# Adding x of the first unit on TensorE through an identity instead of on VectorE

**Trace summary.** One profiled execution on the slowest core, in us unless ns is written; L12 is line 12 of the kernel. 1 busy time (PEld: TensorE's weight loads), 2 busy tenths in 40 slices (PEclk: granted clock), 3 DMA queues, 4 the chain that ended last, 5 costly groups with the idle time before them and its releaser, 6 DMA issues.

```text
span 258.0 us, 4749 instructions; the slowest of 8 cores (255.4 to 258.0 us)
## 1 busy us (share of the span) xinstructions
PE 242.2 (94%) x1657; PEld 148.5 (58%) x1657; DVE 205.4 (80%) x478; ACT 113.4 (44%) x248; POOL 71.1 (28%) x112
## 2 busy tenths in 40 slices
PE   8688889999999999999999999999999999999970
PEld 3464557789975445544554544545677677667630
DVE  3589999999899995469998996389985654967784
ACT  2675844524013420074235424134434649457842
POOL 5145030270002200031020413033445124416465
PEclk9999999999999999999999999999999999999997
DMA  5999980054040157060054753201164200477202
GB/s 97 228 247 199 237 258 4 1 144 86 21 163 3 30 106 171 1 122 0 8 87 81 87 118 73 104 4 26 46 26 89 84 0 0 117 99 95 83 0 81
DMA packets 45149, 22.11 MB, mean 86 GB/s; under 512 B 29252, under 2 KB 42822, under 8 KB 45126
## 3 DMA queue, kind: packets, MB, share of 16 engines
q1 hardware_dynamic: 45126, 21.81, 39.0%
HBM read 12.86 MB, written 2.13 MB: 58 GB/s over the span
## 4 chain that ended last, share of the span: by engine, by line
PE 65%; DVE 13%; DMA 7%; issue 6%; ACT 3%; POOL 3%; SPq 1%; POOLq 0%; DVEq 0%; ACTq 0%
PE banks L666 64%; DMA p<-w_mixer 2%; DMA mk<-mask_rows 2%; POOL side L1444 2%; DVE xm L1288 2%; DMA v<-vs 1%; DVE x L1353 1%; PE banks L716 1%; DMA mask_rows<-maskt 1%; DVE x L1361 1%; POOL rs L1454 1%; DVE wqkv L1093 1%; DVE st L1149 1%; DVE ps L1312 1%; ACT x L1028 1%
## 5 line engine op out<-in xcount | busy, mean ns | idle before, releaser
L666 PE MATMUL banks<-xm,wqkv 128*128 128x256 f16 (+1 forms) x864 | 133.9, 308 | 0.6 <-DVE xm L1288 0.6
L666 PEld LDWEIGHTS banks<-xm,wqkv 128*128 128x128 f16 x864 | 83.5, 98 | 44.9 <-DVE xm L1288 1.2
L1444 POOL TENSOR_TENSOR side<-side,tmp 128x256 f32<-128x256 f32 x48 | 38.3, 797 | 104.5 <-ACT tmp L1020 101.6
L666 PE MATMUL banks<-wo_e,a 128*128 128x512 f16 x192 | 47.6, 379 | 0.0
L1288 DVE TENSOR_TENSOR xm<-x1t,mk 128x2048 f16<-128x2048 f16 (+1 forms) x40 | 40.0, 1013 | 3.7 <-DMA mk<-mask_rows 3.7
L1353 DVE SCALAR_TENSOR_TENSOR x<-banks,cw,x 128x256 f32<-128x256 f32 x64 | 30.8, 481 | 6.2 <-PE banks L666 4.3
L1020 ACT ACTIVATE tmp<-banks,cw 128x256 f32<-128x256 f32 x48 | 20.6, 470 | 19.5 <-issue 16.9
L666 PEld LDWEIGHTS banks<-wo_e,a 128*128 128x128 f16 x192 | 18.4, 98 | 16.2
L666 PE MATMUL banks<-xh,wr 128*128 128x512 f16 (+1 forms) x80 | 19.8, 337 | 2.8 <-DVE wr L1048 1.7
L970 ACT ACTIVATE p<-banks,negmax 128x128 f32<-128x128 f32 (+7 forms) x16 | 11.8, 739 | 22.0 <-DVE negmax L1305 20.7
L1424 POOL TENSOR_TENSOR vp<-mv,epsilons 128x4 f32<-128x4 f32 (+1 forms) x5 | 1.4, 277 | 66.4 <-DVE mv L1160 66.4
(11 more groups left out here) (153 smaller groups left out, 294.6 us busy)
## 6 DMA issues: line engine op xcount, KB each, us to landing
mk<-mask_rows SPq DMA_DIRECT2D x12, 256.0 KB, 4.8
x<-x SPq DMA_DIRECT2D x3, 512.0 KB, 8.8
y<-x SPq DMA_DIRECT2D x3, 512.0 KB, 3.0
xm<-q_proj SPq DMA_DIRECT2D x2, 512.0 KB, 10.3
xm<-k_proj SPq DMA_DIRECT2D x2, 512.0 KB, 11.9
pt<-v_proj SPq DMA_DIRECT2D x2, 512.0 KB, 9.4
x_late<-xt SPq DMA_DIRECT2D x4, 256.0 KB, 6.8
pt<-o_proj SPq DMA_DIRECT2D x1, 1024.0 KB, 13.1
```

The costliest lines, as they stand in the source:

```text
L666: r = pe.matmul(dst, lhsT=w, rhs=m, start=first and n == 0, stop=last and n == len(pairs) - 1)
L1444: pool.tensor_tensor(side[:, j % 2, :], side[:, j % 2, :], tmp[:, n % TMP_RING, :], ALU.add).then_inc(sem("side_added"), 1)
```

**Timings so far.**

| what | value |
|---|---|
| median of 3 runs | 259.88 us (259.61 to 260.33) |
| profiled execution: its own time | 259.75 us |
| its span, slowest core (all: 255.4 to 258.0) | 258.0 us |
| PE (TensorE) busy | 242.2 us, 94% |
| DVE (VectorE) busy | 205.4 us, 80% |
| ACT (ScalarE) busy | 113.4 us, 44% |
| POOL (GpSimd) busy | 71.1 us, 28% |
| chain that ended last | PE 65%; DVE 13%; DMA 7%; issue 6%; ACT 3%; POOL 3% |
| granted clock of the cores | 0.988 to 0.994 |
| 5 us from 25.00: PE, DVE busy | 3.99, 4.58 us |
| 5 us from 30.00: PE, DVE busy | 4.33, 5.00 us |
| 10 us from 40.00: PE, DVE busy | 10.00, 9.69 us |
| loads of x for chunks 0 and 1 | 2 of 256.0 KB, issued at 7.04 us, median 9.2 us to landing |

**Reference program.**

```python
# a gated linear recurrence, residual and layernorm; then routed attention, residual and layernorm
u = x @ Wi.T + bi
g = sigmoid(x @ Wg.T + bg)
h[t] = g[t] * h[t-1] + (1 - g[t]) * u[t]
x1 = layernorm(x + h @ Wo.T + bo)             # eps 1e-5, C = 256
...                                           # logits = normed x1 @ normed sim - sigmoid(gates)
q, k, v = sum over 8 experts of mask_e * (x1 @ W_e)      # D = 128
y = layernorm(x1 + sum over experts of (mask * routing)_e * (causal_attention(q, k, v) @ O_e))
```

**Change tried.** For chunks 0 and 1, x is added in PSUM: the high and the low f16 part of x, which x_split has made, are each multiplied by an identity scaled by 256. It is eight more matmuls of 128 columns in each x1_sum. Their two loads of x (256 KB each) are left out. The statistics and the normalisation of these chunks read PSUM, and the epsilon added to their variance is scaled by 256 squared. The split h gets buffers of its own (hh, hl). The order of the steps is otherwise unchanged.

```diff
+SUMMED = 2
...
-    tanh 2 0 | w_low 1 0 | x_load 2 | mask_turn 0 | tanh 2 1 | x1_add 1 0 | spread 0 | mask 0 0 | spread 1 | load_x 0 |
+    tanh 2 0 | w_low 1 0 | x_load 2 | mask_turn 0 | tanh 2 1 | x1_add 1 0 | spread 0 | mask 0 0 | spread 1 |
...
-qkv 0 0 0 | mask 0 2 | x_split 3 0 | ln_apply 1 | load_x 1 | load_qkv 0 0 | w_high 2 0 | scan_in 2 1 | mask 0 3 | x_split 3 1 |
+qkv 0 0 0 | mask 0 2 | x_split 3 0 | ln_apply 1 | load_qkv 0 0 | w_high 2 0 | scan_in 2 1 | mask 0 3 | x_split 3 1 |
...
+        if name == "x1_sum" and c < SUMMED:
+            signal, reads = "x1_ready", 2
...
+        ident_up = sb("ident_up", [P, P], f16)
+        hh = sb("hh", [P, 2, KC, HT], f16)
+        hl = sb("hl", [P, 2, KC, HT], f16)
... x1_sum, on TensorE
                 pe.matmul(bank_of("x1_sum", c, g), lhsT=units, rhs=bo_pair.unsqueeze(1).to_broadcast([2, 2, C]), start=True, stop=False)
+                if c < SUMMED:
+                    pe.wait_ge(sem("ident_up"), 1)
+                    for t in range(2):
+                        tok = slice(at.start + (2 * g + t) * P, at.start + (2 * g + t + 1) * P)
+                        for k in range(KC):
+                            for xs in (xh, xl):
+                                pe.matmul(bank_of("x1_sum", c, g)[:, t * C + k * P:t * C + (k + 1) * P], lhsT=xs[:, u % 2, k, tok],
+                                          rhs=ident_up[:, :], start=False, stop=False)
                 wait(pe, "hl_ready", KC * (c + 1))
...
-                        lambda s: wr[:, s, OUT_W, k, :], lambda s: (xh, xl)[s][:, u % 2, k, tok])]
+                        lambda s: wr[:, s, OUT_W, k, :], lambda s: (hh, hl)[s][:, u % 2, k, tok])]
... x_split, on ScalarE
-                if u >= 2:
-                    bank_full(act, *X1_SUMS[u - 2])
+                if u == 2:
+                    bank_full(act, *X1_SUMS[0])
+                elif u > 2:
+                    bank_full(act, "inp", c - 2, 1)
... h_split, on ScalarE (VectorE likewise writes hl from hh)
-                bank_full(act, "inp", c, 1)
+                if u >= 2:
+                    bank_full(act, *X1_SUMS[u - 2])
                 wait(act, "scanned", KC * c + m + 1)
-                act.activation(xh[:, u % 2, m, tok], hbuf[:, m, tok], ACT.Copy).then_inc(sem("hh_ready"), 1)
+                act.activation(hh[:, u % 2, m, tok], hbuf[:, m, tok], ACT.Copy).then_inc(sem("hh_ready"), 1)
... VectorE, once
+            dve.tensor_scalar(ident_up[:, :], identb[:, :], UP, 0.0, ALU.mult, ALU.add).then_inc(sem("ident_up"), 1)
... x1_add, on VectorE
+                if c < SUMMED:
+                    for i in range(2):
+                        dve.bn_stats(st[:, first + i, :], bank_of("x1_sum", c, g)[:, i * C:(i + 1) * C]).then_inc(sem("ln_partial"), 1)
+                    return
... ln_apply, on VectorE
-                    dve.tensor_scalar(x1[:, g, :], x1[:, g, :], mv[:, g, 0:1], rs[:, g:g + 1],
+                    summed = bank_of("x1_sum", c, 0)[:, (g - t.start) * C:(g - t.start + 1) * C] if c < SUMMED else x1[:, g, :]
+                    dve.tensor_scalar(x1[:, g, :], summed, mv[:, g, 0:1], rs[:, g:g + 1],
... ln, on GpSimd
-                pool.tensor_tensor(vp[:, 0, 0:n], mv[:, t, 1], epsilons[:, 0:n], ALU.add).then_inc(sem("ln_var"), 1)
+                pool.tensor_tensor(vp[:, 0, 0:n], mv[:, t, 1], epsilons[:, c < SUMMED, 0:n], ALU.add).then_inc(sem("ln_var"), 1)
```

More of the change, by code:

```diff
@@ L414, in rglru_moe @@
         half_down = sb("half_down", [P, 1], f32)
-        epsilons = sb("epsilons", [P, UT], f32)
+        epsilons = sb("epsilons", [P, 2, UT], f32)
         channels = sb("channels", [P, UT], f32)
@@ L713, in x1_sum @@
                 if (c, g) == (0, 0):
-                    pe.wait_ge(sem("cleared"), 12)
+                    pe.wait_ge(sem("cleared"), 13)
                     pe.wait_ge(sem("bo_split"), 2)
                 pe.matmul(bank_of("x1_sum", c, g), lhsT=units, rhs=bo_pair.unsqueeze(1).to_broadcast([2, 2, C]), start=True, stop=False)
+                if c < SUMMED:
[6 more added lines that the diff above has]
+                                          rhs=ident_up[:, :], start=False, stop=False)
                 wait(pe, "hl_ready", KC * (c + 1))
@@ L1136, in h_split @@
                     dve.tensor_copy(hlast[:, m:m + 1], hbuf[:, m, tok.stop - 1:tok.stop]).then_inc(sem("carried"), 1)
-                dve.tensor_tensor(xl[:, u % 2, m, tok], hbuf[:, m, tok], xh[:, u % 2, m, tok],
+                dve.tensor_tensor(hl[:, u % 2, m, tok], hbuf[:, m, tok], hh[:, u % 2, m, tok],
                                   ALU.subtract).then_inc(sem("hl_ready"), 1)
@@ L1142, in x1_add @@
                 bank_full(dve, "x1_sum", c, g)
+                first = t.start + 2 * g
+                if c < SUMMED:
+                    for i in range(2):
+                        dve.bn_stats(st[:, first + i, :], bank_of("x1_sum", c, g)[:, i * C:(i + 1) * C]).then_inc(sem("ln_partial"), 1)
+                    return
                 wait(dve, f"x_loaded{c}", 16)
-                first = t.start + 2 * g
                 two = x1[:, first:first + 2, :].rearrange("p j c -> p (j c)")
@@ L1391, in _ @@
             pool.memset(roots[:, E:E + UT], -0.5).then_inc(sem("cleared"), 1)
-            pool.memset(epsilons[:, :], EPS).then_inc(sem("cleared"), 1)
+            pool.memset(epsilons[:, 0, :], EPS).then_inc(sem("cleared"), 1)
+            pool.memset(epsilons[:, 1, :], EPS * UP * UP).then_inc(sem("cleared"), 1)
             pool.memset(channels[:, :], float(C)).then_inc(sem("cleared"), 1)
@@ L1396, in _ @@
             pool.memset(minus[:, :], -1.0).then_inc(sem("cleared"), 1)
-            pool.wait_ge(sem("cleared"), 12)
+            pool.wait_ge(sem("cleared"), 13)
             pool.affine_select(out=ident[:, :], in_=ident[:, :], compare_op=ALU.not_equal, fill=1.0, base=0,
@@ L1451, in fin @@
                     pool.tensor_tensor(centre[:, at], mv[:, at, 0], minus[:, 0:n], ALU.mult).then_inc(sem("fin_centre"), n)
-                pool.tensor_tensor(vp2[:, at], mv[:, at, 1], epsilons[:, 0:n], ALU.add).then_inc(sem("fin_var"), n)
+                pool.tensor_tensor(vp2[:, at], mv[:, at, 1], epsilons[:, 0, 0:n], ALU.add).then_inc(sem("fin_var"), n)
                 wait(pool, "fin_var", NT * b + j + n)
```

**After the run.** About level: a run takes 0.34% more time than it did.

After the change the kernel takes 260.94 us (median of 8 runs, 260.36 to 261.94) where the kernel before takes 259.98 us (8 runs of each on the same chips). The ratio is 1.0034, with a 95% interval of 1.0019 to 1.0048. The profiled execution took 260.81 us, with a span of 259.1 us on core 4.

A forecast was written before the change was run, and what follows sets the result against it. TensorE, 94% busy from about 35 us, was taken to set the end. The second chunk's 0.1 us gain was offset by its PSUM read, summing to 0.0 to -0.1 us: 259.8 us, range 259.0 to 260.5.

The forecast's parts named there:

- VectorE loses two additions, TensorE gains eight matmuls a chunk at about 0.5 us: First two chunks: VectorE saves two additions of x, 1.4 us; TensorE gains eight 128-column matmuls per chunk, about 0.5 us each chunk.
- The normalisation costs 0.1 to 0.2 us more from PSUM: VectorE's normalisation, now reading PSUM: two tiles took 0.71 us, estimated 0.1 to 0.2 us more.
- In the first chunk the matmuls come before the saving, and VectorE ends up late: First chunk: VectorE already idles 0.58 us for this sum, so added matmuls come first; VectorE 0.2 us late by 21 us.
- In the second chunk the masks wait for ScalarE's copies anyway: Second chunk: VectorE saves 0.65 us, but masks need ScalarE's first copy; 0.1 us gained, taken back by the PSUM read.
- The sum, 0.0 to -0.1 us: Net forecast change in kernel time from both chunks' costs and savings: 0.0 to -0.1 us.
- The loads left out hardly help: 512 KB less to load ends transfers some 2 us earlier, but hardly anything on this stretch waits for the weights behind.
- So the change is worth what it moves this start of the turn: From about 35 us TensorE, 94% busy, sets the end; only moving the start of turning the second chunk's rows counts.
- the strongest way to the other side: Both additions' time comes through in full, less the PSUM reads, about 1.1 us: 258.8 us; faster by over 0.3%: 0.18.

**Why the prediction was wrong.**

The forecast was 259.8 us, in a range of 259.0 to 260.5, and no measurable change as the likeliest. The kernel took 260.94 us, 0.34% more than the 259.98 us of before.

The main cause: the change has other numbers of instructions per engine, and so the fetches of program code, which are DMA transfers too, fall at other places of the work. At two of those places transfers are in flight that transpose operands of the attention matmuls, and TensorE has to wait for them. In the traced executions this made TensorE wait 0.46 us more near 102 us and 0.86 us more near 239 us (means of the cores), together 1.3 us. Its run from 49 us to the end grew by 1.1 us: a stretch of lower granted clock (0.81 near 115 us on four cores) added 0.3, and a wait of 0.5 us near 164 us, for masks whose rows had landed late in the trace of before, was not there.

With 32 instructions that do nothing added to TensorE's stream in the kernel before, the first of the two waits appeared on all eight cores (1.06 us in the mean), and the time rose by 0.55% (0.21 to 0.90), part of it by a low clock behind the longest wait. With every engine put back to its old number of instructions, the loads left out, h in its own buffers and x left out of the sum, both waits were about those of before, and the ratio was 0.9963 (0.9934 to 0.9992). With all of the change's work in place, but the other engines filled up to their old counts and TensorE's stream longer by 256 instead of 32, the first wait was gone, the second was 0.41 us where it had been 0.38 before and 1.24 after the change, and the ratio was 1.0008 (0.9983 to 1.0032). That interval overlaps the one of the change (1.0019 to 1.0048), so the waits are shown and their whole share in the 0.34% is not. With the identity matmuls alone taken out, the first wait was gone and the ratio still 1.0034 (1.0000 to 1.0067), which is open.

Step by step:

- VectorE loses two additions, TensorE gains eight matmuls a chunk at about 0.5 us: right. The eight took 0.46 us, and the additions are gone.
- The normalisation costs 0.1 to 0.2 us more from PSUM: undersized. Two tiles took 0.97 and 0.99 us where they took 0.71 and 0.73, so 0.26 us more. It did not show in the stretch: with it in place and the other engines' instructions put back to their old numbers, the stretch from 12 to 49 us took no longer than before. The Trainium skill, "VectorE: DVE Perf Modes", section "Why PSUM operands drop a tier", says that a PSUM operand keeps an f32 operation at the single rate; the trace agrees in direction, with a ratio of 1.37 (0.97 / 0.71).
- In the first chunk the matmuls come before the saving, and VectorE ends up late: right in its mechanism. VectorE's wait for this sum grew from 0.58 to 1.13 us.
- In the second chunk the masks wait for ScalarE's copies anyway: right. VectorE now waits 0.45 us there, for that copy. The eight matmuls before it did fit in TensorE's wait for the turned mask, which fell from 1.01 to 0.63 us.
- The sum, 0.0 to -0.1 us: 0.2 to 0.3 us too low. At an undisturbed clock TensorE's work from near 12 us to near 49 us took 36.8 us before and 37.0 after. It was right for the change's own work: with the other engines put back to their old numbers of instructions, four cores took 36.81 us and the others less, and with only the matmuls taken out it stayed at 37.0. The means of all cores, 36.92 and 36.96 us, hide this, as two cores of before had a low clock there.
- The loads left out hardly help: not contradicted, and not measured alone. With every engine at its old count and the identity matmuls left out as well, the ratio was 0.9963 (0.9934 to 0.9992), for the loads, the additions and the missing matmuls together.
- "So the change is worth what it moves this start of the turn": this is the step that failed. The start of the turn is the moment near 35 us from which TensorE has nearly no gap left, and the step took everything behind it as a rigid block, because the diff touches nothing there. But a count of instructions reaches to the end of the program: behind 49 us TensorE took 201.28 us where it had taken 200.19, and 1.3 us of new waiting for the two transposing transfers is in it. The same step made me name only a faster outcome as the strongest way to the other side, and so set the upper end of the range at 260.5 us.

The trace of before could have told where such a block is soft. Behind 52 us TensorE waited for one kind of transfer alone, the transpose of v near 239 us (0.6 us on core 4): there a later landing is paid in full. Near 102 us it did not wait, but the last transpose of pt landed 3.1 to 3.9 us after its issue and TensorE came to it at 4.8 us. That left 0.9 to 1.6 us to spare; after the change the transfer landed at 4.7 to 5.6 us on seven cores.

**What to carry to other kernels.**

When a change adds or removes instructions, look at where the packets of the "instruction" queues (the fetches of program code) fall in the trace, before and after, and whether a transfer that an engine waits for is in flight there. A difference of a few tenths of a per cent between two versions can come from this alone; a control with idle instructions, or one moved on by a whole block, tells it from the effect of the change. One trace of each version is not enough for the sum: low clock stretches and a transfer that is late once (here 0.3 and 0.5 us in the mean of the cores) are of the size of the effect. Issuing a transfer earlier that lands with no slack should make a kernel less sensitive to this; it was not tried here.

**What the runs showed of the hardware.**

TensorE's instructions came in 13 packets of 16 KB in both kernels, on average 249 of its instructions apart (from its 294th to its 3,283rd on core 0). The fetch near 100 us came when TensorE had run 1,470 to 1,476 instructions, before and after alike (core 0); only the work had moved. The Trainium skill, "Runtime: NRT & Kernel Launch", section "Instruction fetch mechanics", says that each sequencer refills its memory through a DMA queue of its own in blocks of 16 KiB, or 256 instructions. The trace agrees for TensorE. It shows only one more such queue, and that one's packets had 8 KB; one of them moved when ScalarE alone got its six instructions back. The same section calls the cost of a block boundary mostly hidden. Here the waits that grew ended on transfers of data, which the fetches delayed: by 0.46 and 0.86 us in the mean of the cores.

The delay near 102 us mostly goes with the length of the packet. By core, after the change:

| core | 0 | 1 | 2 | 3 | 4 | 5 | 6 | 7 |
|---|---|---|---|---|---|---|---|---|
| fetch's packet took, us | 1.4 | 1.1 | 1.8 | 1.3 | 1.8 | 1.2 | 2.2 | 1.3 |
| TensorE waited, us | 0.70 | 0.13 | 0.93 | 0.28 | 1.04 | 0.23 | 0.00 | 0.33 |

Core 6 is the exception; why is open. The eight traced kernels fall into two groups. Four have no wait there: the one before, and the changed one without the identity matmuls, with every count put back, and with TensorE's stream longer by 256. Four have it: the changed one, the one before with 32 idle instructions, and the changed one with all other engines or ScalarE alone put back to their counts. In the four without the wait the fetch came 4.6 us or more after the last transpose's issue (on one core none came), and TensorE began 4.77 or 4.78 us after the issue on all 32 cores. In the four with it the fetch came 2.5 to 3.1 us after the issue on 29 of 32 cores (4.0 to 4.7 on three), and TensorE began later on 30 of the 32, by up to 2.2 us. The two groups touch at 4.6 to 4.7 us, and the two cores without a delay had packets of 2.2 and 2.5 us, among the longest; so neither the start nor the length of the packet tells the wait for certain. Which DMA engine carries a fetch is not in the records, so that the two share one is inferred from this.

Near 239 us a packet of 8 KB, which had taken 0.4 to 0.6 us there before the change, took 1.2 to 2.2 us on seven of eight cores after it, when TensorE's 16 KB came in the same two microseconds, and on these seven TensorE waited 0.99 to 1.65 us for the transpose of v. On the eighth, where TensorE's fetch came 3.1 us after the issue, the packet took 0.6 us and TensorE did not wait at all.
